# Row maxima of an attention stage on 32-row tiles of TensorE, two heads at a time

### What is the reference?

```python
q = apply_rope((x @ Wq.T).reshape(b, t, H, D).transpose(0, 2, 1, 3))
k = apply_rope((x @ Wk.T)[:, None])
v = (x @ Wv.T)[:, None]
scores = jnp.einsum('bhqd,bokd->bhqk', q, k) * D ** (-0.5)
scores = jnp.where(causal[None, None], scores, -jnp.inf)
probs = jax.nn.softmax(scores, axis=-1)
attn = jnp.einsum('bhqk,bokd->bhqd', probs, v)
```

### Which lines change?

The maxima use the rounded part of queries and keys alone (32 rows in place of 96). The queries of four heads lie on four groups of 32 partitions (`qm`), and the keys are loaded four times, once to each group (`km`). A unit is now four heads (one of each group, a PSUM bank for each), issued in two pairs: heads on row groups 0 and 1, and heads on 2 and 3. A period has one such unit (two in some early ones). Its first pair stands behind the first two scores of the period, the values of the period before come behind it, then the other two scores, then the second pair. Score banks go from three to two, banks of maxima from three to four. The summing matmuls of a pair of periods are cut into two halves of 256 columns, in two successive periods. The buffers for the full queries go from four to three, and the rounded queries get four buffers of their own.

```diff
@@ -84,12 +84,15 @@
-    Q_LOADS, K_LOADS = 3 * 16, 2 * 16
+    Q_LOADS, K_LOADS = 3 * 16, 6 * 16
     mid = ExitStack()
     qs_first = sb(mid, "qs0", [SR + 1, H, 2 * P], f32r)
     ks_first = sb(mid, "ks0", [SR + 1, T], f32r)
     vs_first = sb(mid, "vs0", [P, QT, D])
-    s_q_first, s_k_first = sem(mid, "s2_q0"), sem(mid, "s2_k0")
+
+    qm_first = sb(mid, "qm0", [P, NG, 2 * P], f32r)
+    km_first = sb(mid, "km0", [P, T], f32r)
+    s_q_first, s_k_first, s_qm_first = sem(mid, "s2_q0"), sem(mid, "s2_k0"), sem(mid, "s2_qm0")
     def load_queries(eng, q, s, c):
         n = 2 * P * c
@@ -97,7 +100,14 @@
             eng.dma_start(q[row:row + D, :, :].bitcast(f32),
                           q_dram[part].rearrange("g j d n -> d (g j) n")[:, :, n:n + 2 * P]).then_inc(s, 16)
-    def load_keys(eng, k, v, s, b):
+    def load_rounded(eng, q, s, c):
+        n = 2 * P * c
+        eng.dma_start(q[:, :, :].bitcast(f32), q_dram[0].rearrange("g j d n -> (j d) g n")[:, :, n:n + 2 * P]
+                      ).then_inc(s, 16)
+
+    def load_keys(eng, k, km, v, s, b):
+        for j in range(HG):
+            eng.dma_start(km[j * D:(j + 1) * D, :].bitcast(f32), k_dram[0:D, b * T:(b + 1) * T]).then_inc(s, 16)
         eng.dma_start(k[:, :].bitcast(f32), k_dram[:, b * T:(b + 1) * T]).then_inc(s, 16)
         eng.dma_start(v[:, :, :], v_dram[:, b * QT:(b + 1) * QT, :]).then_inc(s, 16)
@@ -191,7 +201,8 @@
                 for r in range(2):
                     wait_alone(pool, s_kv[r], 32 + 32 * (T // CH // 2))
                     wait_alone(pool, s_q[r], 32 + 32 * (T // CH) * (NG // 2))
-                load_keys(pool, ks_first, vs_first, s_k_first, 0)
+                load_rounded(pool, qm_first, s_qm_first, 0)
+                load_keys(pool, ks_first, km_first, vs_first, s_k_first, 0)
                 load_queries(pool, qs_first, s_q_first, 0)
             @block.tensor
@@ -302,6 +313,7 @@
+
...
@@ -309,14 +321,15 @@
         QC = 2
         CQ = QC * P
...
-        SLOTS = 4
+        SLOTS, MSLOTS = 3, 4
         column = lambda g: g % QC * P
         RING = 4
-        SBANKS, MBANKS, OUT, DEN = 3, 3, 6, 7
+        SBANKS, MBANKS, OUT, DEN = 2, HG, 6, 7
+        HALF = HG * P // 2
         PARTS = 5
         MB = 8
         ENDS = 4
-        most = lambda p: 5 if p < 64 else 4
+        most = lambda p: 2 if p < 64 and p % 4 == 3 else 1
         periods = [(g, j) for g in range(TILES) for j in range(tile(g) + 1)]
         NP = len(periods)
         first = [periods.index((g, 0)) for g in range(TILES)]
@@ -336,19 +349,20 @@
+
         units = [(g, c, k, w, h, n) for g in range(TILES) for c, (k, w, n) in enumerate(chunks_of_keys(g))
-                 for h in range(0, H, n)]
+                 for h in range(0, NG, n)]
...
         for p in reversed(range(NP)):
-            while left and len(of_period[p]) < most(p) and units[left - 1][0] and p < shift_at[units[left - 1][0]]:
+            while left and len(of_period[p]) < most(p) and units[left - 1][0] and p < shift_at[units[left - 1][0]] - 1:
                 left -= 1
                 of_period[p].insert(0, left)
...
-                assert periods[p][0] + MB > g and (g // QC < SLOTS or p > last[(g // QC - SLOTS) * QC + QC - 1] + 2)
+                assert periods[p][0] + MB > g and (g // QC < MSLOTS or p > first[(g // QC - MSLOTS) * QC + 1] + 1)
         last_unit = {u[0]: m for m, u in enumerate(units)}
@@ -362,34 +376,50 @@
         pairs = [(first[g] + j, first[g] + j + 1) for g in range(TILES) for j in range(0, tile(g), 2)]
         pair_at = {b: k for k, (a, b) in enumerate(pairs)}
-        sums = []
+
+
+        sums, sums_in, sum_end = [], [], {}
         for p, (g, j) in enumerate(periods):
             if p in pair_at or p == last[g]:
-                sums.append((g, pair_at.get(p), p, j in (0, 1), p == last[g]))
-        sums_in = {p + 2: n for n, (g, k, p, a, b) in enumerate(sums)}
-        sums_done = {g: n + 1 for n, (g, k, p, a, b) in enumerate(sums) if b}
-        pair_sum = {k: n for n, (g, k, p, a, b) in enumerate(sums) if k is not None}
+                begin = j in (0, 1)
+                at = p + 2
+                if sums:
+                    at = max(at, sums_in[-1] + (1 if begin else 0))
+                if p in pair_at:
+                    sums += [(g, pair_at[p], p, 0, HALF, begin, p == last[g]),
+                             (g, pair_at[p], p, HALF, HALF, False, p == last[g])]
+                    sums_in += [at, at + 1]
+                else:
+                    sums.append((g, None, p, 0, 2 * HALF, begin, True))
+                    sums_in.append(at)
+                    assert at < p + RING
+                sum_end[g] = sums_in[-1]
+        sums_done = {s[0]: n + 1 for n, s in enumerate(sums)}
+        pair_sum = {s[1]: n for n, s in enumerate(sums) if s[1] is not None}
         PIECES = 4
         pieces_in = {}
         for g in range(TILES):
             for i in range(PIECES):
-                pieces_in[max([last[g] + 3] + [p + 1 for p in list(pieces_in)[-1:]])] = (g, i)
+                pieces_in[max([sum_end[g] + 1] + [p + 1 for p in list(pieces_in)[-1:]])] = (g, i)
         normal_in = {g: p for p, (g, i) in pieces_in.items() if i == PIECES - 1}
...
+        assert max(sum_end.values()) < LAST
...
         for p, (g, j) in enumerate(periods):
             if (j == 2 and tile(g) >= QT - 11) or (j == 8 and tile(g) >= QT - 5):
                 piece_at[p] = len(piece_at)
-        assert len(piece_at) == NSPLIT and len(sums_in) == len(sums)
+        assert len(piece_at) == NSPLIT
         with ExitStack() as st:
             qs = [qs_first] + [sb(st, f"qs{r}", [SR + 1, H, CQ], f32r) for r in range(1, SLOTS)]
+            qm = [qm_first] + [sb(st, f"qm{r}", [P, NG, CQ], f32r) for r in range(1, MSLOTS)]
...
+            km = [km_first, sb(st, "km1", [P, T], f32r)]
...
@@ -397,7 +427,7 @@
...
-            mparts = sb(st, "mparts", [P, MB, H, PARTS])
+            mparts = sb(st, "mparts", [P, MB, HG, NG, PARTS])
...
@@ -405,6 +435,8 @@
...
             s_q = [s_q_first] + [sem(st, f"s2_q{r}") for r in range(1, SLOTS)]
...
+            s_qm = [s_qm_first] + [sem(st, f"s2_qm{r}") for r in range(1, MSLOTS)]
+            rounded = lambda c: (s_qm[c % MSLOTS], 16 * (c // MSLOTS) + 16)
             q_loaded = lambda c: (s_q[c % SLOTS], Q_LOADS * (c // SLOTS) + Q_LOADS)
             k_loaded = lambda b: (s_k[b % 2], K_LOADS * (b // 2) + K_LOADS)
...
@@ -416,13 +448,16 @@
             s_wl, s_whi, s_wlo, s_wst = sem(st, "s2_wl"), sem(st, "s2_whi"), sem(st, "s2_wlo"), sem(st, "s2_wst")
             block = st.enter_context(nc.Block())
             score_bank = lambda n: n % SBANKS
-            max_bank = lambda m: SBANKS + m % MBANKS
+            max_bank = lambda j: SBANKS + j
+
+            MX = 2
             @block.gpsimd
             def _(pool):
                 def add_pair(k):
                     a, b = pairs[k]
                     if k >= 2:
+
                         pool.wait_ge(s_den, pair_sum[k - 2] + 1)
                     for u in range(0, UN, 2):
                         pool.wait_ge(s_ex, item[("scores", b, u + 1)] + 1)
@@ -436,12 +471,20 @@
                     pool.tensor_tensor(wlo[:, :], raw[:, :], whi[:, :].bitcast(f32), ALU.subtract).then_inc(s_wlo, 1)
                 pool.memset(ones[:, :], 1.0).then_inc(s_ones, 1)
+                load_rounded(pool, qm[1], s_qm[1], 1)
                 load_queries(pool, qs[1], s_q[1], 1)
-                for c in range(2, SLOTS):
-                    pool.wait_ge(*q_loaded(c - 1))
-                    load_queries(pool, qs[c], s_q[c], c)
-                load_keys(pool, ks[1], vs[1], s_k[1], 1)
+                load_rounded(pool, qm[2], s_qm[2], 2)
+                load_rounded(pool, qm[3], s_qm[3], 3)
+                pool.wait_ge(*q_loaded(1))
+                load_queries(pool, qs[2], s_q[2], 2)
+                pool.wait_ge(*q_loaded(2))
+                load_keys(pool, ks[1], km[1], vs[1], s_k[1], 1)
                 for p, (g, j) in enumerate(periods):
+                    if j == 0 and g % QC == 1 and g // QC + MSLOTS < CHUNKS:
+
+                        pool.wait_ge(s_mx, MX * (last_unit[g] + 1))
+                        c = g // QC + MSLOTS
+                        load_rounded(pool, qm[c % MSLOTS], s_qm[c % MSLOTS], c)
                     if p in pair_at:
                         add_pair(pair_at[p])
                     if p == last[g] and g % QC == QC - 1 and g // QC + SLOTS < CHUNKS:
@@ -453,7 +496,7 @@
                         pool.wait_ge(s_pv, first[g - 3])
                         b = batch(g) + 1
-                        load_keys(pool, ks[b % 2], vs[b % 2], s_k[b % 2], b)
+                        load_keys(pool, ks[b % 2], km[b % 2], vs[b % 2], s_k[b % 2], b)
                     if p - 3 in piece_at:
                         rest_of_weights(piece_at[p - 3])
@@ -507,6 +550,8 @@
                     g, j = periods[p]
                     r = g // QC % SLOTS
```

(87 more changed lines are left out.)

### What did one profiled run look like?

The page is one execution under the profiler, slowest core; times in us unless marked ns, Lnnn a source line. Parts: engine busy times, 40 slices in busy tenths (PEclk is TensorE's granted clock), DMA queues, the critical chain, the costliest instruction groups (busy, mean ns, idle before and its releaser), DMA issues. The chain is left out here.

```text
span 4802.5 us, 70238 instructions
## 1 busy us (share of the span) xinstructions
PE 4482.6 (93%) x23502; PEld 2955.6 (62%) x23589; DVE 2593.8 (54%) x4264; ACT 1953.0 (41%) x3508; POOL 1915.8 (40%) x1319
## 2 busy tenths in 40 slices
PE   6778999999999999999997995989999999998999
PEld 5654445444444445444443554868888888876888
DVE  4336887778776877778772554312222222221777
ACT  1113556656665566656663111112222222221554
POOL 0003657656765667656663002621111111111555
PEclk9888999999999999999999997999999999999999
DMA  4453212232222312132113445221112311134555
GB/s 162 160 159 95 79 39 72 66 87 66 74 66 61 87 54 72 59 84 67 45 51 98 167 166 196 60 100 57 59 59 103 111 57 61 57 133 173 178 182 172
DMA packets 232216, 467.07 MB, mean 97 GB/s; under 512 B 27133, under 2 KB 96638, under 8 KB 229070
## 3 DMA queue, kind: packets, MB, share of 16 engines
q1 hardware_dynamic: 187698, 323.44, 19.1%
q0 software_dynamic: 44320, 140.98, 11.2%
HBM read 282.62 MB, written 181.18 MB: 97 GB/s over the span
## 5 line engine op out<-in xcount | busy, mean ns | idle before, releaser
L654 DVE TENSOR_REDUCE mparts<-psum 128x1 f32<-128x512 f32 (+2 forms) x2176 | 1371.9, 682 | 484.6 <-PE psum L538 299.2
L429 POOL TENSOR_TENSOR both<-probs 128x1024 f32<-128x1024 f32 x512 | 1224.2, 2412 | 784.2 <-ACT probs L604 724.0
L604 ACT ACTIVATE probs<-psum 128x512 f32<-128x512 f32 x2176 | 1183.8, 600 | 778.9 <-PE psum L512 627.7
L538 PE MATMUL psum<-ks,qs 96*128 96x512 f32 (+2 forms) x2816 | 999.5, 395 | 43.4 <-DVE mparts L654 25.3
L512 PE MATMUL psum<-qs,ks 97*128 97x512 f32 x2176 | 927.2, 429 | 23.3 <-DMA qs<-mrow 17.3
L538 PEld LDWEIGHTS psum<-ks,qs 96*128 96x128 f32 x2816 | 516.1, 195 | 584.7 <-DVE mparts L654 376.6
L868 PE MATMUL psum<-wbuf,e_xh 128*128 x2176 | 642.1, 376 | 43.8 <-issue 42.3
L553 PE MATMUL psum<-probs,vs 128*32 128x512 f32 x4352 | 588.5, 613 | 0.0
L512 PEld LDWEIGHTS psum<-qs,ks 97*128 97x128 f32 x2176 | 421.9, 195 | 110.6 <-ACT probs L604 48.3
L868 PEld LDWEIGHTS psum<-wbuf,e_xh 128*128 128x128 f32 x2176 | 406.1, 190 | 103.0 <-issue 66.2
L947 DVE SCALAR_TENSOR_TENSOR e_h<-psum,rlist,e_g 128x448 f32<-128x448 f32 x136 | 93.0, 684 | 679.3 <-ACT e_g L909 679.3
(11 more groups left out here) (181 smaller groups left out, 5422.6 us busy)
## 6 DMA issues: line engine op xcount, KB each, us to landing
wbuf<-w_dram SPq DMA_DIRECT2D x20, 2816.0 KB, 13.7
qs<-q_dram POOLq DMA_DIRECT2D x96, 512.0 KB, 6.8
r_dram<-y SPq DMA_DIRECT2D x136, 256.0 KB, 2.0
raw<-in_w_all SPq DMA_DIRECT2D x64, 396.0 KB, 4.2
w_dram<-whi SPq DMA_DIRECT2D x64, 396.0 KB, 2.4
w_dram<-wlo SPq DMA_DIRECT2D x64, 396.0 KB, 3.2
xt<-in_x_t POOLq DMA_DIRECT2D x16, 1024.0 KB, 7.9
q_dram<-qhi SPq DMA_DIRECT2D x64, 256.0 KB, 2.1
```

The lines of the kernel that those rows point to most:

```text
L429: pool.tensor_tensor(both[:, k % 2, u:u + 2, :], probs[:, a % RING, u:u + 2, :], probs[:, b % RING, u:u + 2, :], ALU.add).then_inc(s_both, 1)
L538: mm = nc.tensor.matmul(psum[:, bank, i * w:(i + 1) * w], qs[r][0:SR, h + i, cols], ks[batch(g) % 2][0:SR, k:k + w], start=(i == 0 or not ...
L604: nc.scalar.activation(probs[:, p % RING, u, :], psum[:, score_bank(n), :], ACT.Exp, scale=SCALE).then_inc(s_ex, 1)
L654: nc.vector.reduce_max(mparts[:, g % MB, h:h + n, c], psum[:, max_bank(m), :].rearrange("p (h w) -> p h w", w=w), axis=AX.X).then_inc(s_re ...
```

### What were the times without the change?

| | before |
|---|---|
| time, median of 3 | 4788.52 us |
| profiled execution | 4804.2 us |
| its span | 4802.5 us |
| TensorE (PE) matmul busy | 4482.6 us, 93% |
| VectorE (DVE) busy | 2593.8 us, 54% |
| ScalarE (ACT) busy | 1953.0 us, 41% |
| GpSimd (POOL) busy | 1915.8 us, 40% |
| maxima matmuls, busy and count | 999.5 us, x2816 |
| reduces of the maxima, busy and count | 1371.9 us, x2176 |

### Did it help?

New time over old: 1.0329, so slower.

The changed kernel takes 4951.65 us (median of four runs, 4932.69 to 4967.01) against 4789.57 us for the kernel before (four runs): 1.0329 times its time, 95% interval 1.0310 to 1.0348. It is 162 us slower. The profiled execution has a span of 4942.8 us, against 4802.5 us.

The account below looks back on a forecast made before the run. TensorE was taken to bound attention. Per period, 0.48 us saved by overlapping pairs, less 0.28 us for four changes and 0.04 us for cut sums, left 0.16 us, 87 us in 544 periods: 4700 us, between 4560 and 4840 us.

Parts of the forecast that it names:

- TensorE bounds the stage: In attention, TensorE's matmuls fill 585.74 of 600 us, against 472.67 us on VectorE and 363.23 us on ScalarE.
- the two maxima of a pair overlap: Maxima matmuls on separate row groups run together, so a period pays twice 0.24 us for four maxima: 0.48 us less.
- the price of a change of division: On TensorE, six changes a period in place of two, some 0.07 us each: four more cost 0.28 us.
- the cutting of the sums: Summing matmuls cut into halves add perhaps 0.04 us more a period.
- Two score banks should do: A pair and the values stand between the scores and give the exp its 0.60 us, so two banks suffice.
- The strongest way to a slower kernel: Each change empties the array for 0.16 us, or pairs run serially; four changes cost 0.64 us, near 4890 us; slower 0.27.

### Why was the prediction wrong?

4700 us, between 4560 and 4840 us, was forecast; the measured time is 4951.65 us.

**The main cause.** The new order costs the time: the values stand between the scores and half a sum stands at the end of each period, so TensorE changes the division of its array more often (the whole array for scores, groups of 32 rows for the pairs, groups of 32 columns for values and sums). Done alone on the kernel before, with its full-row maxima and its three score banks, this order took 4930.19 us against 4789.22 us, 141 us more; the whole change loses 162 us. With the row tiles alone taken out of the changed kernel it took 4937.02 us. On top of the order, the row tiles gain by overlap and lose by two more changes a period and a lower clock, which nearly cancel.

**That TensorE bounds the stage** was right. After the change its matmuls still fill 586.52 us of 600 us, and a period went from 4.01 to 4.29 us, while VectorE's busy time in 600 us fell from 472.67 to 428.09 us.

**That the two maxima of a pair overlap**, worth 0.48 us a period by itself, was right. Two fill 0.50 us together where a single record lasts 0.40 us, and in a run with four heads at once four fill 0.51 us.

**The step that failed is the price of a change of division.** The prediction said "some 0.07 us a change, so four more cost 0.28 us". It read the step from the last score into the values, 0.31 us instead of 0.24 us, and the way back from the sums, 0.97 us instead of 0.89 us, and took each for a whole change. But the first matmul behind a change is late for its successor as well: it takes 0.34 us to the next start instead of 0.24 us, and the last one ahead of a change takes 0.32 to 0.33 us. A way into the values and back, two changes, so costs 0.09 + 0.11 + 0.10 us, 0.30 us, where the prediction had 0.14 us. The weights of that first matmul are not loaded ahead: the load's record starts together with the matmul's, where in the kernel without row tiles the loads of the maxima, which follow scores without a change, start 0.23 us ahead. How much of the delay is that load is not shown. In a period of the changed kernel, 3.75 us long, the work without any change is two times 0.48 us for scores, two times 0.24 us for pairs, 0.89 us for values and 0.44 us for half a sum (taken as half of the values), 2.77 us; the other 0.98 us are six changes, 0.16 us each. The time of the order done alone gives 0.13 us each. At 0.16 us four more changes cost 0.65 us, not 0.28 us, and with 0.48 us saved by the overlap a period loses 0.17 us where a gain of 0.16 us was forecast, 92 us in 544 periods. The further 0.04 us that the prediction put on the cutting of the sums had no row behind it, and no run prices it apart. The Trainium skill states in "TensorEngine Tiling (Array Packing)", section Key Properties, that changing the tiling mode drains TensorE; the longer steps on both sides of a change agree with it.

**The row tiles gain little after their own changes, and the clock takes that back.** With them taken out, two scores and two maxima took 1.15 us in place of 1.09 us. Each pair saves 0.24 us by its overlap and adds one more change of division on the way from the scores to the values or sums. The 0.06 us left over, twice a period, are some 60 us in all and did not show in the time: without row tiles the kernel took 4937.02 us against 4951.65 us, hardly apart. Its clock stood at 0.50 for 34 us of attention against 137 us; if half of that time is lost (an estimate; the values take 1.94 us at 0.50 and 1.06 us at 1.00), that is some 50 us in its favour.

**"Two score banks should do"** was right for the order as it stands only: the exps of two scores end just ahead of the next two scores, at 2302.43 us for a score at 2302.47 us. With the values and sums back at the end of the period, on full-row maxima but with two score banks, the third and fourth score of a period wait for the exps of the first two, and the kernel took 4995.12 us; with both halves of the sums in one period, which leaves one place in two periods uncovered, the changed kernel took 4989.99 us. The four banks that the maxima have here leave two for the scores, and with two the old order is no way out. Row tiles with three score banks were not run.

**The strongest way to a slower kernel** that the prediction named was an array that empties at each change, at 0.16 us a change, which gave 4890 us. The price agrees with the gaps; that it is the emptying alone is not shown, and the prediction took the 0.16 us from how long a record outlasts the distance of two starts, so some luck is in the match. It is still 62 us short. The granted clock, which the prediction left out, is one part: in attention it stood at 0.50 for 70 us before and 137 us after, by the same estimate 35 against 68 us lost, 33 us more. In the profiled executions attention grew by 136 us; 92 us by the sum above and these 33 us leave some 11 us that are not accounted for. The rest of the 162 us lies between executions, as the two profiled ones differ by 140 us only.

### What carries over to other kernels?

When an engine's work is reordered, count the changes of the array's division in a period and price one from both sides: the last start ahead of it and the first start behind it. In this kernel a change cost 0.13 to 0.16 us, more than half of the 0.24 us that one matmul of 512 columns costs, so matmuls of one division belong together, and a pair on row tiles has to share its visit with more work than itself. Before more PSUM banks are given to one use, look at what then waits for the banks that are left, and at which work has to stand in between to cover that wait.

### What did the runs show of the hardware that was not expected?

In the profiled executions all kernels with the maxima on row tiles were granted a lower clock over their span, 0.947 to 0.958, than those with full-row maxima, 0.967 to 0.969 (over all executions 0.945 to 0.963 against 0.963 to 0.972). The busy times of PE, PEld, DVE, ACT and POOL around one fall in the changed kernel, with the clock behind them:

```profile
636.00:655.50 19.50, 16.28 (x122) 6.53 (x122) 17.67 (x27) 9.34 (x17) 11.32 (x5) 1.00 0.16 55
655.50:676.00 20.50, 20.50 (x74) 6.12 (x67) 8.01 (x13) 6.44 (x12) 7.04 (x3) 0.50 0.08 22
676.00:700.00 24.00, 23.74 (x157) 8.67 (x156) 18.62 (x30) 13.26 (x25) 13.66 (x8) 1.00 0.30 66
```

Ahead of it TensorE was busy 16.28 of 19.50 us, and it had waited for VectorE's maxima:

```profile
653.53 0.50 PE L584 MATMUL psum<-km,qm 32*128 32x512 f32 x2 [2.33 <-DVE mparts L712]
654.73 0.50 PE L584 MATMUL psum<-km,qm 32*128 32x512 f32 x2 [0.69 <-DVE mparts L712]
...
657.80 1.94 PE L600 MATMUL psum<-probs,vs 128*32 128x512 f32 x8
```

TensorE waits twice, 2.33 and 0.69 us, and from 655.50 us on the array runs at 0.50 (1.2 GHz instead of 2.4): the values take 1.94 us instead of 1.06 us, and 20.5 us bring 74 matmuls where 24 us bring 157 afterwards. The Trainium skill says in "TensorE: Matmul & The Clock Gate", section What's actually happening, that the clock follows how busy TensorE has been; this fall behind a wait agrees with it. Why kernels on row tiles spend more time at the lower clock was not settled. In the changed kernel the falls are not more but longer: in attention the clock stood at 0.50 in 12 stretches in the kernel before, 70 us in all, and in 10 in the changed one, 137 us in all.
